# An attention and mixture kernel whose row maxima and query projections are issued one step sooner

## The chip, the cores and the metric

One Trainium2 chip, eight cores, all running the same program on two of the sixteen batches each. The time is that of the slowest core in device microseconds; lower is better. TensorE is called PE in the rows (its weight loads PEld), VectorE DVE, ScalarE ACT, GpSimd POOL, SyncE SP.

## What is computed

Sixteen batches of 256 tokens attend to 1601 context rows with 16 heads of 64 over one shared pair of keys and values; beside it runs a gated feed-forward part, and behind it a mixture of eight experts of which two are taken for each token.

```python
xn, cn = layer_norm(layernorm(x)), layer_norm(context)
q = (xn @ Wq).reshape(b, n, 16, 64).transpose(0, 2, 1, 3) * 64 ** -0.5
k, v = split(cn @ Wkv)                       # 64 columns each, one for all heads
attn = softmax(einsum('bhid,bjd->bhij', q, k))
out = einsum('bhij,bjd->bhid', attn, v).reshape(b, n, 1024) @ Wo
out = out + (silu(gate) * h) @ Wff2          # h, gate = split(xn @ Wff1)
x = x + tanh(g_xattn) * out
# experts: z = layernorm(x); the two largest of softmax(z @ router_w.T), normed, as weights
x = x + tanh(g_ffn) * sum_e(w_e * (gelu(z @ w1[e]) @ w2[e]))
```

## The kernel before

**Rounds and steps.** A core has two batches; a round r takes four heads of one batch (1024 columns of queries), so there are 8 rounds, 4 for each batch. A round has 13 steps (KT), one for each tile of 128 context rows (the last has 65). Step s = 13 r + kt. In step s TensorE issues the first half of the scores of step s + 2 (`ahead`, lines 1388 and 1389: high and low parts of the queries against the keys), one or two side jobs, the weighing of the values of step s (`weigh`, lines 1411, 1413, 1415), the second half of the scores of step s + 2, and the remaining side jobs. ScalarE takes four exponentials of a step's scores (lines 573, 575, 579, 585), VectorE the low part of the first half of the probabilities (line 1028), GpSimd that of the second half (line 764; from step 91 on VectorE does this too, line 1034). Each engine runs its own list in order; semaphores tie them.

**The shift.** The softmax subtracts from each query an estimate of its largest score, as one more row of the low queries (row 64 of QL). For round r it comes from 32 side jobs "max" (8 tiles of queries by 4 chunks of keys): TensorE multiplies 128 queries by some 400 keys (line 1293), VectorE takes the maximum (line 984). Behind the last of them VectorE makes the shift (`group_shift`, lines 802 to 811), and SyncE issues four small transfers mxT to QL (line 414). TensorE waits for them ahead of the first score of the round, which it issues in step kt = 11 of the round before (LAG = 2):

```python
if kt == 0 and u == 0:
    pe.wait_ge(shift_in, 64 * (r + 1))
```

**Side jobs and their places.** `_place_jobs` fixes the step of most side jobs by hand: the queries' projection "q" of round r + 2 in step 6 of round r, the turned keys "t" and keys "kv" of the second batch, its values "v", the feed-forward's second product "ff2", the output projection "wo" and others. `plan` then spreads the maxima: those of round r may stand in a window of 13 steps that ends with step kt = MAX_END of round r - 1, each put where the most loaded of three engines (by a table of loads) grows least, with at most 3 in a step with another side job and at most 4 in others:

```python
window = range(max(0, (r - 1) * KT - PRE), (r - 1) * KT + MAX_END + 1)   # PRE = KT - 1 - MAX_END
```

Ten of the 32 maxima of round 1 are done ahead of step 0 (EARLY); all of round 0's are. A side job uses one of three banks in turn; TensorE waits until the job three before it has been read out. The evacuation of a projection or another non-maximum is done one step after its product: ScalarE writes the high part of the queries (line 480), VectorE the low part (line 796) between the first and the other maxima of its step, and SyncE copies the high part to the other half of the partitions (line 408), which the first maximum of the round that uses them waits for.

**Beside the first steps.** In steps 0 to 3 of round 0 VectorE also takes the statistics of the second batch's context (line 885), behind its maxima of the step; in step 6 it makes a first guess of the reciprocal roots (lines 890, 893). GpSimd works on them in its steps 4 to 9, ahead of that step's low part of the probabilities: in step 4 it waits for the statistics, in step 7 for the guess (lines 706 to 728). In steps 83 to 87 VectorE normalises the first batch's tokens for the experts (lines 903 to 925), and from step 87 on it splits the experts' weights (lines 968, 970).

Of the kernel before, what the change touches and what calls it, by code (L numbers as in the profile page):

```python
# [66 lines left out]
ALONE = NS - KT  # L67
SPLIT_AT = NS - KT - 4
LIFT = 22.0
MAX_END = 8  # L70
PRE = KT - 1 - MAX_END
EARLY = 10
VSPLIT = [(0, 7), (7, KT)]
# [18 lines left out]
def _place_jobs():  # L92
    def at(r, kt, *job):
        FIXED.setdefault(r * KT + kt, []).append(job)

    for r in range(R):
        if r + 1 < R:
            at(r + 1, 2, "otr", r)
        if r + 2 < R:
            at(r, 6, "q", r + 2)  # L100
    for m in range(NK):
        at(1, (1, 4, 8, 11)[m], "t", m)
        at(2, (0, 1, 3, 4)[m], "kv", m)
    for u in range(2):
        at(3, (5, 8)[u], "v", u)

    at(0, 3, "ff2", 0)
    at(0, 7, "ff2", 1)
    at(4, 4, "wo", 0, 0)
    at(4, 7, "wo", 0, 1)  # L110
    at(6, 3, "str", 0)
    at(6, 12, "zt", 0)
    at(7, 1, "lt", 0)
    at(7, 2, "ltr", 0)
    at(7, 10, "cwt", 0)
    at(7, 11, "pick", 0, 0)
    at(7, 12, "pick", 0, 1)

    at(R - 1, 7, "wo", 1, 0)
    FIXED[NS] = [("otr", R - 1), ("wo", 1, 1), ("str", 1), ("pick", 0, 2), ("pick", 0, 3), ("zt", 1), ("lt", 1),  # L120
                 ("ltr", 1), ("cwt", 1), ("pick", 1, 0), ("pick", 1, 1), ("outt", 0), ("pick", 1, 2), ("pick", 1, 3),
                 ("outt", 1)]

_place_jobs()


# [11 lines left out]
def plan():  # L140
# [8 lines left out]
    for r in range(1, R):  # L149
        window = range(max(0, (r - 1) * KT - PRE), (r - 1) * KT + MAX_END + 1)  # L150
        count = dict.fromkeys(window, 0)
# [1411 lines left out]
```

## Time and profile before

| | us |
|---|---|
| median of 3 runs (lowest to highest) | 387.65 (385.39 to 388.03) |
| profiled execution, whole / span of its slowest core | 386.07 / 384.3 |
| spans of the eight cores | 382.1 to 384.3 |
| busy of the slowest core: PE, DVE, ACT, POOL | 345.0, 311.2, 302.4, 139.8 |

The profile is of the slowest core, number 5. A busy time overlaps with others; what counts is what an engine waits for at a given place. In a row of the timeline the start and the duration come first, then engine, line, operation and shapes, and in brackets how long the engine stood idle before and what ended that. Round 0 begins on TensorE at about 50.8 us (its first weighing), round 1 at 92.6, round 7 at 291.4; what follows the rounds is mainly the experts.

### The profile page before, as it was taken

Reading aid. Unit: us, or ns where it says so; the run is one execution under the profiler, and the core shown is the slowest. Engines: PE = TensorE matmul, PEld = TensorE weight load, DVE = VectorE, ACT = ScalarE, POOL = GpSimd, SP = SyncE. Lnnn points to the kernel's source line nnn. Section 1 sums busy time; section 2 is a strip of 40 time slices with the busy share of each in tenths; the row PEclk is TensorE's granted clock in tenths of the full one; section 3 lists DMA queues with packets and bytes.
Section 4 is the critical chain, followed back from the end, with each engine's and each line's share of the span. In section 5 each row is a group of like instructions: output and inputs, shape, how many; then the busy total and the mean of one; then the engine's idle time right before and its main releaser. Section 6 shows DMA issues by size and latency. Waiting matters only on the chain.

```text
span 384.3 us, 9542 instructions; the slowest of 8 cores (382.1 to 384.3 us)
## 1 busy us (share of the span) xinstructions
PE 345.0 (90%) x3802; PEld 276.8 (72%) x3802; DVE 311.2 (81%) x674; ACT 302.4 (79%) x582; POOL 139.8 (36%) x151
## 2 busy tenths in 40 slices
PE   0689799879999999999999999999978899979995
PEld 0455478658887677787788788778756678969894
DVE  4889797666888889988887798898999897677675
ACT  1485757567998998999897799988879989658782
POOL 3307535565667444454444355444440000000000
PEclk9999989898999999999999999999999999999999
DMA  6433391100010011001000100100000000000000
GB/s 173 139 72 113 96 304 41 29 2 1 2 29 3 2 34 42 3 2 30 2 3 2 29 3 2 30 0 3 2 1 2 3 2 2 0 3 0 15 3 15
DMA packets 6585, 11.86 MB, mean 31 GB/s; under 512 B 1290, under 2 KB 4108, under 8 KB 6540
## 3 DMA queue, kind: packets, MB, share of 16 engines
q1 hardware_dynamic: 5196, 6.98, 7.3%
q0 software_dynamic: 1056, 4.19, 3.8%
q8 instruction: 30, 0.49, 0.5%
q14 instruction: 15, 0.12, 0.1%
q10 hardware_dynamic: 288, 0.07, 0.1%
HBM read 8.00 MB, written 0.26 MB: 22 GB/s over the span
## 4 chain that ended last, share of the span: by engine, by line
PE 61%; DVE 15%; ACT 7%; issue 5%; DMA 4%; SPq 3%; DVEq 2%; POOL 2%; POOLq 1%
PE PS L1388 10%; PE PS L1293 9%; PE PS L1389 8%; PE PS L1436 5%; PE PS L1454 5%; PE PS L1411 4%; PE PS L1415 4%; PE PS L1413 4%; DMA QL<-mxT 3%; SPq L414 3%; DVE cm L984 2%; DVE PL L1028 2%; PE PS L1247 2%; DVE w_lo L970 2%; PE PS L1325 2%
## 5 line engine op out<-in xcount | busy, mean ns | idle before, releaser
L984 DVE TENSOR_REDUCE cm<-PS 128x1 f32<-128x400 f32 x224 | 121.0, 569 | 32.5 <-PE PS L1293 30.7
L764 POOL TENSOR_TENSOR PL<-P,PH 128x512 f16<-128x512 f32 (+1 forms) x91 | 106.0, 1165 | 112.8 <-ACT P L585 110.9
L1388 PE MATMUL PS<-QH,K 128*128 128x512 f32 (+1 forms) x208 | 97.2, 467 | 8.6 <-DVE PL L1028 4.7
L1411 PEld LDWEIGHTS PS<-VH,PH 128*128 128x128 f16 (+1 forms) x832 | 75.5, 98 | 26.5 <-issue 16.2
L1411 PE MATMUL PS<-VH,PH 128*128 128x65 f16 (+1 forms) x832 | 89.4, 197 | 5.2 <-DVE PL L1034 2.9
L1413 PE MATMUL PS<-VL,PH 128*128 128x64 f16 (+1 forms) x832 | 88.3, 194 | 0.0
L1415 PE MATMUL PS<-VH,PL 128*128 128x65 f16 (+1 forms) x832 | 88.1, 195 | 0.0
L579 ACT ACTIVATE PH<-PS 128x512 f16<-128x512 f32 (+1 forms) x104 | 62.1, 597 | 27.3 <-PE PS L1389 26.0
L1389 PE MATMUL PS<-QL,K 128*128 128x512 f32 (+1 forms) x208 | 82.8, 398 | 0.0
L1415 PEld LDWEIGHTS PS<-VH,PL 128*128 128x128 f16 (+1 forms) x832 | 77.2, 98 | 0.0
L1413 PEld LDWEIGHTS PS<-VL,PH 128*128 128x128 f16 (+1 forms) x832 | 77.2, 99 | 0.0
L1028 DVE TENSOR_TENSOR PL<-PS,PH 128x512 f16<-128x512 f32 (+1 forms) x104 | 70.7, 680 | 2.3 <-ACT PS L575 1.7
L1293 PE MATMUL PS<-K,QH 128*128 128x400 f32 x224 | 68.8, 357 | 2.5 <-DVE QL L796 0.8
L573 ACT ACTIVATE PH<-PS 128x512 f16<-128x512 f32 (+1 forms) x104 | 62.7, 603 | 9.5 <-PE PS L1389 9.1
L575 ACT ACTIVATE PS<-PS 128x512 f32<-128x512 f32 (+1 forms) x104 | 63.6, 612 | 0.0
L585 ACT ACTIVATE P<-PS 128x512 f32<-128x512 f32 (+1 forms) x104 | 61.8, 594 | 0.0
L1293 PEld LDWEIGHTS PS<-K,QH 128*128 128x128 f32 x224 | 42.2, 190 | 18.3 <-DVE cm L984 3.0
L1388 PEld LDWEIGHTS PS<-QH,K 128*128 128x128 f32 (+1 forms) x208 | 39.0, 187 | 18.1 <-DVE PL L1028 7.2
L1389 PEld LDWEIGHTS PS<-QL,K 128*128 128x128 f32 (+1 forms) x208 | 39.1, 188 | 3.1 <-issue 0.7
L1454 PE MATMUL PS<-QH,w_hi 128*128 128x256 f32 x64 | 18.9, 295 | 2.6 <-DVE QL L1039 2.1
L1436 PE MATMUL PS<-z_hi,w_hi 128*128 128x256 f32 x64 | 19.0, 297 | 0.4 <-ACT P L596 0.4
L1454 PE MATMUL PS<-QH,w_lo 128*128 128x256 f32 x64 | 18.0, 282 | 0.0
(199 smaller groups left out, 516.8 us busy)
## 6 DMA issues: line engine op xcount, KB each, us to landing
w_raw<-w_dram POOLq DMA_DIRECT2D x2, 2048.0 KB, 14.8
QH<-QH SPq DMA_DIRECT2D x8, 256.0 KB, 2.9
K<-K SPq DMA_DIRECT2D x2, 416.0 KB, 4.0
ctx_sb<-ctx_dram SPq DMA_DIRECT2D x3, 256.0 KB, 5.5
ctx_sb<-ctx_dram SPq DMA_DIRECT2D x1, 768.0 KB, 5.1
wq_sb<-Wq_dram SPq DMA_DIRECT2D x1, 512.0 KB, 6.9
w_raw<-Wff_dram SPq DMA_DIRECT2D x1, 512.0 KB, 9.0
wo_sb<-Wo_dram SPq DMA_DIRECT2D x1, 512.0 KB, 10.8
```

The costliest lines, as they stand in the source:

```text
L573: nc.scalar.activation(PH[0:kp, s % PRING, 0:CH], half_bank(s, 0)[0:kp, :], ACT.Exp, scale=SCALE).then_inc(exp_done, 1)
L575: nc.scalar.activation(half_bank(s, 0)[0:kp, :], half_bank(s, 0)[0:kp, :], ACT.Exp, scale=SCALE).then_inc(exp_done, 1)
L579: nc.scalar.activation(PH[0:kp, s % PRING, CH:GC], half_bank(s, 1)[0:kp, :], ACT.Exp, scale=SCALE).then_inc(exp_done, 1)
L764: nc.gpsimd.tensor_tensor(PL[0:kp, s % PRING, CH:GC], P32[0:kp, s % 2, CH:GC], PH[0:kp, s % PRING, CH:GC], ALU.subtract).then_inc(lo_rest, 1)
L984: dve.tensor_reduce(cm[:, m // MC, m % MC:m % MC + 1], bank[:, 0:MCHUNKS[m % MC][1]], AX.X, ALU.max).then_inc(free, 1)
L1028: dve.tensor_tensor(PL[0:kp, s % PRING, 0:CH], half_bank(s, 0)[0:kp, :], PH[0:kp, s % PRING, 0:CH], ALU.subtract).then_inc(lo_dve, 1)
L1293: mm = pe.matmul(bank[:, 0:w], QH[:, col:col + P], K1[r // G][:, c0:c0 + w], start=True, stop=True)
L1388: pe.matmul(bank, K1[b][:, ks], QH[:, c0:c0 + CH], start=True, stop=False)
L1389: pe.matmul(bank, K2[b][:, ks], QL[:, c0:c0 + CH], start=False, stop=True).then_inc(scores_done, 1)
L1411: pe.matmul(O[:, half, o0:o0 + DH + 1], hi, VH[0:kp, b, kt, :], start=(kt == 0 and k == 0), stop=False, skip_group_check=True)
L1413: pe.matmul(O[:, half, o0:o0 + DH], hi, VL[0:kp, b, kt, :], start=False, stop=False, skip_group_check=True)
L1415: mm = pe.matmul(O[:, half, o0:o0 + DH + 1], lo, VH[0:kp, b, kt, :], start=False, stop=(kt == KT - 1), skip_group_check=True)
```

## The change

Three numbers change. The window of each round's maxima ends one step sooner (and begins one step sooner, as PRE follows); the queries' projection moves from step 6 to step 5; the first of the two turned values moves from step 5 of round 3, where a projection now stands, to step 3.

```diff
-MAX_END = 8
+MAX_END = 7
 PRE = KT - 1 - MAX_END
...
         if r + 2 < R:
-            at(r, 6, "q", r + 2)
+            at(r, 5, "q", r + 2)
...
     for u in range(2):
-        at(3, (5, 8)[u], "v", u)
+        at(3, (3, 8)[u], "v", u)
```

No instruction is added or removed. By the planner's own rule the maxima then stand as follows (the window of round 1 is cut off at step 0, so it has 8 steps instead of 9 for 22 maxima):

| step | 0 | 1 | 2 | 3 | 4 | 5 | 6 | 7 | 8 | 9 | 10 | ... | 84 | 85 | 86 | 87 on |
|---|---|---|---|---|---|---|---|---|---|---|---|---|---|---|---|---|
| maxima before | 2 | 1 | 1 | 3 | 3 | 3 | 3 | 3 | 3 | 2 | 2 | | 3 | 3 | 2 | 0 |
| maxima after | 3 | 2 | 2 | 3 | 4 | 3 | 2 | 3 | 3 | 3 | 2 | | 3 | 2 | 0 | 0 |
| other job before | | | | ff2 | | | q | ff2 | | | | | | | | |
| other job after | | | | ff2 | | q | | ff2 | | | | | | | | |

In the rounds between, counts of a step change by one at most, apart from steps 5 and 6 of some rounds, where the queries' projection and the maxima change places.

## Rows read from the trace of the kernel before

**Rows 1.** The page, part 4: the chain that ended last, by engine.
```profile
PE 61%; DVE 15%; ACT 7%; issue 5%; DMA 4%; SPq 3%; DVEq 2%; POOL 2%; POOLq 1%
```

**Rows 2.** Waits, whole span: engine, tile, line <- releaser: us, times, longest.
```profile
DVE cm L984 <- PE PS L1293: 30.7, 50, 2.5
...
PEld PS L1388 <- DMA QL<-mxT: 4.8, 5, 2.3
PE PS L1388 <- DVE PL L1028: 4.7, 9, 2.0
...
PE PS L1388 <- DMA QL<-mxT: 2.5, 4, 1.8
...
PE PS L1411 <- POOL PL L764: 2.2, 2, 1.8
```

**Rows 3.** Timeline, round 0's last maximum to round 1's first score (start, duration, engine, line).
```profile
79.52 0.58 DVE L984 TENSOR_REDUCE cm<-PS 128x1 f32<-128x402 f32 x1 [0.60 <-PE PS L1293]
...
80.93 2.80 SPq L414 DMA_DIRECT2D QL<-mxT  x4
...
86.10 0.19 PEld L1388 LDWEIGHTS PS<-QH,K 128*128 128x128 f32 x1 [2.27 <-DMA QL<-mxT]
86.10 0.50 PE L1388 MATMUL PS<-QH,K 128*128 128x512 f32 x1 [1.78 <-DMA QL<-mxT]
```

**Rows 4.** The chain in order of time: the shift row's landing, start and us.
```profile
83.10 2.95 DMA QL<-mxT
...
185.70 1.75 DMA QL<-mxT
```

**Rows 5.** Timeline, weight loads ahead of a round's first score, two later rounds.
```profile
120.26 0.19 PEld L1388 LDWEIGHTS PS<-QH,K 128*128 128x128 f32 x1 [0.75 <-DMA QL<-mxT]
...
253.13 0.19 PEld L1388 LDWEIGHTS PS<-QH,K 128*128 128x128 f32 x1 [0.65 <-DMA QL<-mxT]
```

**Rows 6.** Timeline of VectorE, round 0: maxima, statistics, root guess, low queries.
```profile
50.98 1.04 DVE L984 TENSOR_REDUCE cm<-PS 128x1 f32<-128x400 f32 x2
51.94 0.86 DVE L885 BATCH_NORM_STATS2 stats<-ctx_sb 128x6 f32<-128x128 f32 x4
...
69.39 0.17 DVE L893 TENSOR_SCALAR kroot<-kroot 128x13 int32<-128x13 int32 x1
...
70.66 1.38 DVE L796 TENSOR_TENSOR QL<-PS,QH 64x512 fp32r<-64x512 f32 x2
```

**Rows 7.** Timeline of GpSimd, round 0, steps 4 and 7.
```profile
60.27 0.22 POOL L706 TENSOR_TENSOR kmean<-stats 128x13 f32<-128x13 f32 x1 [2.74 <-DVE stats L885]
...
69.64 0.21 POOL L722 TENSOR_TENSOR kwork<-kroot 128x13 f32<-128x13 f32 x1 [2.34 <-DVE kroot L893]
...
71.14 1.15 POOL L764 TENSOR_TENSOR PL<-P,PH 128x512 f16<-128x512 f32 x1
```

**Rows 8.** Timeline of TensorE, round 0, second half of step 7's weighing.
```profile
72.34 0.20 PE L1411 MATMUL PS<-VH,PH 128*128 128x65 f16 x1 [1.83 <-POOL PL L764]
```

**Rows 9.** Timeline of VectorE, maxima of steps 85 and 86.
```profile
276.39 1.67 DVE L984 TENSOR_REDUCE cm<-PS 128x1 f32<-128x402 f32 x3
...
279.25 1.05 DVE L984 TENSOR_REDUCE cm<-PS 128x1 f32<-128x400 f32 x2
```

**Rows 10.** Timeline of TensorE, second half of step 86's scores.
```profile
283.31 0.51 PE L1388 MATMUL PS<-QH,K 128*128 128x512 f32 x1 [1.99 <-DVE PL L1028]
```

**Rows 11.** Instructions on the tile zroot: ns least/median/most, first and last start.
```profile
L918 DVE SCALAR_TENSOR_TENSOR zroot<-zvar,zroot x6: 160/161/1070, 275.6 to 338.9; 128x2 f32<-128x2 f32 x6
```

**Rows 12.** Timeline of GpSimd beside the longest of these.
```profile
281.33 1.15 POOL L764 TENSOR_TENSOR PL<-P,PH 128x512 f16<-128x512 f32 x1 [1.70 <-ACT P L585]
```

**Rows 13.** Stretches: us, busy us of PE, PEld, DVE, ACT, POOL, clock, DMA share, GB/s.
```profile
88.00:92.00 4.00, 4.00 (x43) 3.21 (x41) 1.76 (x5) 2.09 (x5) 1.24 (x2) 0.69 0.00 0
```

**Rows 14.** Cores: span and mean granted clock.
```profile
core 5: 384.3 us, clock 0.986
...
core 7: 383.7 us, clock 0.984
```

## What I predict, and how

> **What bounds the kernel now.** I read the chain of waits first: TensorE holds 61% of it, VectorE 15%, the DMA engines 4% and SyncE's queue 3% [rows 1]. So in the middle of the kernel a microsecond counts where TensorE stands still, and the waits by engine say for what: 2.5 us for the transfer of the shift row QL<-mxT (4.8 us in the weight-load queue, five times), 4.7 us for VectorE's low parts of the probabilities, 2.2 us for GpSimd's [rows 2]. The first is what the change goes for. The timeline at the end of round 0 shows its whole course: the last maximum starts on VectorE at 79.52, SyncE issues four small transfers from 80.93 on, and TensorE, which has to have the row before it can start round 1's first score, starts it at 86.10 after 1.78 us of standing still, 2.27 us in its weight loads [rows 3]. The transfer itself takes 2.95 us to land in that round and 1.75 us in a later one [rows 4]. Four later rounds show the same wait, 0.52 to 0.75 us each in the weight loads, the first and the last of them in [rows 5]; the other two boundaries show none.
>
> **The shift row one step sooner.** Last maximum, the reduction over chunks, the transposition and the four issues all move from step 8 to step 7 of each round, as one piece and in the same order on VectorE and SyncE. SyncE's queue also gets the copy of the queries one step sooner, ahead of the shift row as before, so neither passes the other; no wait is added. From the last maximum to the landing are 86.05 - 79.52 = 6.5 us [rows 3, 4], and a step more of room is 2.1 to 2.9 us against a longest wait of 2.27 us, so I take all five waits as gone. A wait costs between what TensorE shows and what its weight loads show, as the loads run ahead of the products: round 0 between 1.78 and 2.27 us, taken as 2.0; the four others between 0.7 us (2.5 less 1.8) and 2.5 us (4.8 less 2.3) [rows 2], taken as 1.9, nearer the loads, since a held load restarts the whole pipeline. Sum: -3.9.
>
> **What the first round pays.** Here nothing can be spread over an earlier step: the 22 maxima that were issued in steps 0 to 8 must go into 0 to 7. By the planner's table VectorE has 1, 2, 3, 3, 4, 4 more behind it after steps 0 to 5 and 3 more after step 6. It is full there: between 50.98 and the next step's work stand two maxima in 1.04 us (0.5 each) and the statistics of the second batch's keys, 0.86 us in each of three steps [rows 6]. GpSimd waits for these statistics until 60.27 and for VectorE's first guess of the roots (line 890, just before 69.39) until 69.64, 2.74 and 2.34 us idle [rows 6, 7]; behind each of these waits stand, on GpSimd's one queue, four small operations and the step's low parts of the probabilities, which end at 71.14 + 1.15 = 72.29 [rows 7]. TensorE is waiting for them: 1.83 us until 72.34 [rows 8]. So lateness of VectorE in steps 0 to 6 passes through GpSimd straight to TensorE. Three maxima more before the statistics: 3 x 0.5 = 1.5 us. And the queries' low part, 1.38 us, stood after the guess (70.66 against 69.39 [rows 6]); taken one step sooner, it is evacuated in step 6 ahead of it. Together +2.9 us at 72.34. Below, this could be nothing, as VectorE itself waited 30.7 us over the span for products to reduce [rows 2] and some of that lies in this round; above, each of the three could hold VectorE until its product comes, up to 2.5 us, the longest such wait [rows 2]: 3 x 2.5 + 1.38 = 8.9. I take 2.9, because the guess is released by VectorE and not by a product. One maximum more stands in step 9, 0.2 us of TensorE at most. After that TensorE has the row in time: it resumes at 72.34 + 2.9 = 75.2, the last maximum starts on VectorE some 2 us later, and 6.5 us on, by 84, the row has landed; the first score, which without its wait would have started at 86.10 - 1.78 = 84.3, is due at 84.3 + 2.9 + 0.2 = 87.4. Round 0 in sum: 2.9 + 0.2 - 2.0 = +1.1.
>
> **The rounds between.** Maxima and queries move together, so in rounds 1 to 5 every step has what its neighbour had; the work of a round is the same and the pace is TensorE's. The step after the queries pays their wait for a bank wherever it stands. Cost: nothing, covered by this one-for-one exchange; the first product of the second batch's values (step 5 to 3) likewise, as its keys are long there. Only the four shorter waits go: -1.9, already counted.
>
> **The end.** After step 86 there are no maxima left, and what was squeezed into the first round is missing here: step 85 has two instead of three, step 86 none instead of two. VectorE sets the pace there: it runs without a gap from 276.39, three maxima in 1.67 us, two more at 279.25 [rows 9], and TensorE waits 1.99 us for it at 283.31 [rows 10]. Three times 0.5 us is -1.5, if VectorE keeps the pace; if ScalarE, busy too, takes it over, nothing. I take 1.5, from the row of TensorE's wait.
>
> The Trainium skill, "SBUF — State Buffer", section "Who interferes with whom", says that a VectorE instruction with two inputs in SBUF and a GpSimd instruction reading SBUF exclude each other for the whole instruction; by it this gain depends on where VectorE's small operations come to lie against GpSimd's. The rows that bear on it: the update of the root takes 0.16 us in the median and 1.07 us once [rows 11], and that once GpSimd's low parts run from 281.33 to 282.48 [rows 12]. Two such meetings more would cost 2 x 0.91 = 1.8 us.
>
> **The clock.** After the wait at 86.10 the granted clock of this core falls: 0.69 in the mean from 88 to 92 us [rows 13], that is, partly at 1.2 instead of 2.4 GHz. This core, 5, ends last at 384.3 us; core 7 ends at 383.7 [rows 14]. Without that stall core 5 may gain more than the others, but then another core ends last, so at most 0.6 counts. I take 0.3, since round 0's longer wait for GpSimd may cost some core the same.
>
> **Sum.** +1.1 - 1.9 - 1.5 - 0.3 = -2.6 us. The profiled execution took 386.07 us (span 384.3): 383.5. The median of the runs shown is 387.65, 1.6 above it: 385.05, forecast 385.0.
>
> **Rivals.**
> - *VectorE's own waiting takes up the extra maxima.* Then TensorE's wait for GpSimd stays at 1.83 us, and -2.0 - 1.9 - 1.5 = -5.4 gives 382.3. For it: VectorE's 30.7 us of waiting for products. Against it: GpSimd is the one that waits for VectorE, twice, in just these steps.
> - *The first window is too short* (ends slower). The extra maxima each hold VectorE until their product comes, and GpSimd's chain is late by up to 8.9 us: 8.9 - 2.0 - 1.9 - 1.5 = +3.5, 391.1. It decides from a delay of 5.4 us on, low parts of step 7 ending after 77.7 instead of 72.29. Against it: only 3 maxima and one subtraction are added.
> - *The meetings of VectorE and GpSimd at the end* cost 1.8 us: 386.8. For it the row of 1.07 us; against it that only one in six of these updates met one. The page named above states this rule.
> - *The change does nothing*: the row comes sooner, but TensorE waits at the same place for VectorE's low parts, as it already does nine times for 4.7 us [rows 2]; only first-round and end effects remain and cancel: 387.5. Against it: what ended TensorE's 1.78 us at 86.10 was the transfer, and VectorE's low parts were done by then [rows 3].
>
> **How the numbers follow.** Likeliest 0.54, with a range of its own of 383.2 to 386.8 (the shorter waits between 0.7 and 2.5, the end between 0 and 1.5); VectorE takes it up 0.24; meetings 0.08; nothing 0.06; first window too short 0.08. About 1% (3.9 us) is what a measurement of this kernel can tell from no change. Below 383.8 lie nearly all of the second case and a small part of the first: 0.28. Above 391.5 lies the upper half of the slower case: 0.05. The rest, 0.67, is within 1%. The range leaves out the slower case and a little at the fast end: 382.2 to 388.0.
>
> **What would show it.** Right: no wait for QL<-mxT at any round's start; the root's guess on VectorE near 72.3 instead of 69.39; TensorE's wait for GpSimd in step 7 of round 0 ending near 75.2; round 1's first score near 87 and not 86.10; TensorE's wait of 1.99 us at step 86 down to about half a microsecond. Wrong: TensorE resuming in step 7 before 73.5 (second case) or after 77.7 (slower case); a new wait for VectorE or for the queries' copy at the first maximum of a round; VectorE's lead of 1.5 us at the end lost before step 91.

## The result, and the profile after

The changed kernel takes 384.47 us (median of eight executions), the kernel before on the same chip 387.42 us. The ratio is 0.9911, 95% interval 0.9882 to 0.9941, that is -3.4 us (-2.3 to -4.6); the medians differ by -2.95. The forecast was 385.0 us, a change of -2.6. One of the eight executions was in the chip's slower state (412.0 us, cores 4 to 7 at a granted clock of 0.83 to 0.90), and the ratio leaves it out.

The page is of core 3 this time; the chain that ended last, by engine:

```profile
PE 69%; DVE 12%; ACT 8%; issue 5%; DVEq 2%; DMA 2%; POOL 2%; POOLq 1%; SPq 0%
```

Against [rows 1] the DMA engines go from 4% to 2% and SyncE's queue from 3% to 0%: the shift row is off the chain. The waits over the whole span, answering [rows 2]:

```profile
POOL kwork L722 <- DVE kroot L893: 5.2, 1, 5.2
...
PE PS L1411 <- POOL PL L764: 4.8, 3, 2.6
PE PS L1388 <- DVE PL L1028: 4.3, 7, 2.0
...
POOL kmean L706 <- DVE stats L885: 3.4, 1, 3.4
```

No wait for QL<-mxT is left, on this core or any other. What grew is GpSimd's wait for VectorE's guess of the roots (2.34 us in [rows 7]) and TensorE's wait for GpSimd's low parts (2.2 us in [rows 2]). VectorE's low parts still cost TensorE 4.3 us. The timeline of core 3 through round 0, rows of VectorE, GpSimd and TensorE in order of time, answering [rows 3, 6, 7, 8]:

```profile
63.16 0.22 POOL L708 TENSOR_TENSOR kvar<-stats 128x13 f32<-128x13 f32 x1
65.61 1.15 POOL L764 TENSOR_TENSOR PL<-P,PH 128x512 f16<-128x512 f32 x1 [2.23 <-ACT PS L575]
66.82 0.20 PE L1411 MATMUL PS<-VH,PH 128*128 128x65 f16 x1 [1.98 <-POOL PL L764]
...
74.15 1.38 DVE L796 TENSOR_TENSOR QL<-PS,QH 64x512 fp32r<-64x512 f32 x2
75.56 0.57 DVE L984 TENSOR_REDUCE cm<-PS 128x1 f32<-128x400 f32 x1
...
76.30 0.18 DVE L893 TENSOR_SCALAR kroot<-kroot 128x13 int32<-128x13 int32 x1
76.55 0.21 POOL L722 TENSOR_TENSOR kwork<-kroot 128x13 f32<-128x13 f32 x1 [5.18 <-DVE kroot L893]
...
78.04 1.15 POOL L764 TENSOR_TENSOR PL<-P,PH 128x512 f16<-128x512 f32 x1
79.25 0.20 PE L1411 MATMUL PS<-VH,PH 128*128 128x65 f16 x1 [2.65 <-POOL PL L764]
...
82.12 2.81 SPq L414 DMA_DIRECT2D QL<-mxT  x4
```

Two things are to be seen. The low queries (L796) now stand ahead of the guess, GpSimd idles 5.18 us for it, and TensorE resumes at 79.25: the chain that the prediction described. And at 65.61 there is one that it did not have: GpSimd's own operation ends at 63.38, and the next starts 2.23 us later. The profile puts that on ScalarE (ACT PS); the experiments show another cause.

Since the cores differ, I count a round from the start of its first weighing (line 1411) to that of the next round, in the timeline of each core. Medians over the eight cores, us:

| | before | window alone | projections alone | after |
|---|---|---|---|---|
| round 0 | 40.6 | 36.9 | 41.2 | 39.5 |
| rounds 1 to 5 | 165.6 | 171.8 | 164.2 | 163.6 |
| rounds 6 and 7, to the last weighing's start | 64.6 | 63.3 | 64.3 | 63.9 |

What follows the last weighing is 61.5 in all four. The metric is the slowest core, and it does not move with the median one:

```profile
core 3: 382.8 us, clock 0.985
core 4: 382.8 us, clock 0.987
core 5: 376.7 us, clock 0.994
```

The other five lie between; in [rows 14] core 5 was the slowest. The same wait in step 7 of round 0 (3.19 us from the start of the first half of the weighing to that of the second, on every core) is followed by a lower granted clock on cores 0, 2 and 4 only. Two stretches behind it:

```profile
core 2: us, PE busy (x) PEld busy (x) DVE busy (x) ACT busy (x) POOL busy (x), PEclk, DMA share, GB/s
...
75.00:80.00 5.00, 4.94 (x25) 4.10 (x26) 1.86 (x5) 1.47 (x3) 3.82 (x11) 0.66 0.01 2
...
core 5: us, PE busy (x) PEld busy (x) DVE busy (x) ACT busy (x) POOL busy (x), PEclk, DMA share, GB/s
...
75.00:80.00 5.00, 5.00 (x65) 4.28 (x64) 3.98 (x10) 3.53 (x8) 4.27 (x9) 1.00 0.01 2
```

Core 2 runs partly at 1.2 GHz (0.66 in the mean) and issues 25 products where core 5 issues 65; its step 7 takes 8.52 us, that of core 5 6.86.

### The profile page after: what moved, and what is told of

Its sections match the earlier page's. It is cut to its first block, busy times and chain, and to the rows that moved or that the text cites. A ratio compares the mean times of both kernels' runs of the same rounds, so it can differ in the third digit from the quotient of the medians.

```text
span 382.8 us, 9542 instructions; the slowest of 8 cores (376.7 to 382.8 us)
## 1 busy us (share of the span) xinstructions
PE 343.7 (90%) x3802; PEld 277.2 (72%) x3802; DVE 309.2 (81%) x674; ACT 301.9 (79%) x582; POOL 139.3 (36%) x151
## 4 chain that ended last, share of the span: by engine, by line
PE 69%; DVE 12%; ACT 8%; issue 5%; DVEq 2%; DMA 2%; POOL 2%; POOLq 1%; SPq 0%
PE PS L1388 12%; PE PS L1389 10%; PE PS L1293 9%; PE PS L1411 5%; PE PS L1436 5%; PE PS L1454 5%; PE PS L1415 5%; PE PS L1413 5%; DVE PL L1028 2%; PE PS L1247 2%; PE PS L1325 2%; DMA ctx_sb<-ctx_dram 2%; POOL PL L764 2%; PE PS L1190 2%; DVE w_lo L970 1%
```

## The experiments

**The shorter window alone**, on the kernel before:

```diff
-MAX_END = 8
+MAX_END = 7
```

> The maxima's window ends one step sooner, the queries' projection stays in step 6 (and the value in step 5). Theory A (the gain is the wait for the shift row, and moving the projections is only needed so that the last maximum isn't queued behind their low part): no wait for QL<-mxT or at most some tenths of a us, rounds 1 to 6 some 1.5 to 2.4 us shorter than before; the low part of the queries (1.38 us) now stands on VectorE ahead of the last maxima of step 7, and the copy of the queries has one step less until the first maximum that uses it, so that a wait for QH<-QH of up to 1 us a round can come up; ratio to before 0.990 to 0.998. Theory B (what counts is where the projections stand): ratio 0.998 to 1.003, with the rounds as long as before.

393.24 us, ratio 1.0142 (1.0102 to 1.0181): slower, which neither expectation had. Round 0 is the shortest of the four in the table, 36.9, so the maxima put ahead of the statistics (two more here, three in the changed kernel) show no cost in its length. The rounds after it pay: step 7 of rounds 1, 2, 3 and 5 takes 4.2 to 4.3 us, before 2.4 to 2.6. The timeline of core 4 at such a step:

```profile
148.66 0.51 SPq L408 DMA_DIRECT2D QH<-QH  x1
...
151.58 0.30 PEld L1293 LDWEIGHTS PS<-K,QH 128*128 128x128 f32 x2 [2.04 <-issue]
151.61 0.61 PE L1293 MATMUL PS<-K,QH 128*128 128x400 f32 x2 [1.64 <-issue]
```

and what the line of the maxima's products waits for over the span, products and weight loads counted each (before: 0.7 us, twice, under "issue"):

```profile
  issue: 16.0, 10
```

The profile names no releaser, but the transfers' list gives the copy of the queries 2.9 us from issue to landing, and 148.66 + 2.9 = 151.56. The first products of the maxima of the round after next, now due a step sooner, stand waiting for that copy: 1.6 us at this place, where the expectation allowed up to 1 us a round. So the window alone loses, and moving the projections with it takes this wait away (0.7 us, twice, in the changed kernel, as before). The slowest core of its four executions stood 4 to 7 us above the median core, with a mean clock of 0.972 to 0.985: some cores have falls of the clock in the rounds after the first, too.

**The projections alone**, on the kernel before (and the values' first product):

```diff
-            at(r, 6, "q", r + 2)
+            at(r, 5, "q", r + 2)
...
-        at(3, (5, 8)[u], "v", u)
+        at(3, (3, 8)[u], "v", u)
```

> Only the queries' projection (step 6 to 5) and the first value (step 5 to 3) are moved, the window of the maxima stays. Theory A: the waits for QL<-mxT stay, some 4.8 us of the weight loads in all, and the guess of the roots on VectorE comes later by about 1.4 us in round 0; ratio 0.998 to 1.006. Theory B: the gain is here, ratio about 0.991 to 0.994, with the rounds 1 to 6 some 2 us shorter.

387.2 us, ratio 0.9991 (0.9962 to 1.0020). Rounds 1 to 5 gain 1.4 although the row is still awaited:

```profile
PEld PS L1388 <- DMA QL<-mxT: 1.8, 4, 0.8
```

That row is of core 4, and less than the 4.8 us of [rows 2]; but step 10 of rounds 1, 2, 3 and 5, in which the row is awaited, gains only 0.2 in sum. So the projections' place has a price of its own. In round 4 step 7, where an output projection (job "wo") stands, falls from 4.79 to 3.86 us, as the queries' projection is no longer its neighbour; step 5, which has it now, rises from 2.12 to 2.97. Over steps 5 to 7 that is -0.47. In the median round 0 gives 0.6 back; its step 7 takes 8.3 to 9.6 us with the low queries ahead of the guess.

**The first round's window as it was**, on the changed kernel:

```diff
-        window = range(max(0, (r - 1) * KT - PRE), (r - 1) * KT + MAX_END + 1)
+        window = range(max(0, (r - 1) * KT - PRE), (r - 1) * KT + MAX_END + 1 + (r == 1))
```

> As the changed kernel, but the window of round 1 alone keeps its last step (0 to 8). Theory A: rounds 1 to 6 are as short as in the changed kernel (some 196.0 us against 198.5 before); round 0 keeps its wait for QL<-mxT (about 2 us), and TensorE's wait for GpSimd in step 7 ends about 1.5 us sooner after the first weighing than in the changed kernel; the two cancel, ratio 0.989 to 0.994. Rival (the first round's wait is most of the gain): ratio 0.996 or more. Rival (the first round pays much more than its wait brings): ratio below 0.988.

387.24 us, ratio 0.9983 (0.9954 to 1.0012): the whole gain is gone, as the first rival had it. Rounds 1 to 5 are as in the changed kernel (163.8), round 0 takes 42.7. The first score of round 1 waits again, here on core 1:

```profile
90.76 0.51 PE L1388 MATMUL PS<-QH,K 128*128 128x512 f32 x1 [1.74 <-DMA QL<-mxT]
```

and step 7 takes 8.3 to 9.8 us, the clock falling on all eight cores and not on three. The second half of step 7 does start sooner (22.2 us after the round's start on an undelayed core, after the change 23.4), but the rest of the round, 19.4 us against 15.0 (means), gives back more. Of these 4.4 us, 1.8 lie in step 10, where the row is awaited, 0.6 in step 9, and 1.4 in the rest of step 7, where the clock falls; why it falls on all cores here is not shown. I had thought that the first round pays for its maxima; the late row costs it about as much as they do (1.8 against 1.9 us, GpSimd's stop in step 4 left out), and the longer steps 7 and 9 come on top.

**The later root steps one step later**, on the changed kernel. GpSimd's three operations that need VectorE's guess leave step 7:

```diff
-                    if s in (4, 5, 6, 7, 8, 9):
-                        second_moments(s - 4)
+                    if s in (4, 5, 6, 8, 9, 10):
+                        second_moments(s - 4 - (s > 6))
```

> The changed kernel with GpSimd's three last operations on the roots one step later each (steps 8, 9, 10 instead of 7, 8, 9), so that GpSimd doesn't wait for VectorE's guess ahead of the low parts of step 7. Theory A (the first round pays through this wait): TensorE's wait of 2.6 us in step 7 goes, and with it the fall of the granted clock that followed it on half of the cores; round 0 is 2 to 3.5 us shorter than in the changed kernel, ratio to before 0.982 to 0.987. Rival (GpSimd's queue is simply too full there and the wait turns up in steps 8 to 10): ratio 0.990 to 0.993 as for the changed kernel.

379.99 us, ratio 0.9802 (0.9774 to 0.9829), a little more than expected. Step 7 falls from 6.86 us (8.5 on three cores) to 4.37 on every core, the second half of its weighing starts 0.38 us after the first instead of 3.19, and behind it no core's clock falls any more in round 0; round 0 is 36.4. The low parts of the probabilities no longer queue behind an operation that waits.

**VectorE's guess ahead of step 6's maxima and low queries**, on the changed kernel, with GpSimd's order left alone:

```diff
+                    if s == 6:
+                        beside(s)
                     maxes = [x for x in JOBS[s] if x[0][0] == "max"]
...
-                    beside(s)
+                    if s != 6:
+                        beside(s)
```

> The changed kernel with VectorE's first guess of the roots put ahead of the maxima and the queries' low part of step 6, nothing else. Theory A (the low part of the queries, 1.38 us, and the maxima ahead of it make the guess late, and TensorE pays it through GpSimd): the guess comes 2 to 3 us sooner, TensorE's wait for GpSimd in step 7 falls from 2.6 to under 1 us, round 0 is 1.4 to 3 us shorter, ratio 0.981 to 0.987. Rival (GpSimd itself is late there, by its small operations): the wait falls by less than 0.5 us, ratio 0.989 to 0.993.

379.65 us, ratio 0.9816 (0.9758 to 0.9873). The page is of core 6:

```profile
POOL kwork L722 <- DVE kroot L893: 2.3, 1, 2.3
PE PS L1414 <- POOL PL L764: 2.3, 2, 2.1
```

Step 7 takes 4.04 to 4.08 us on all cores, round 0 35.5 in the median. So the change is held back by the order of VectorE's list in step 6, through GpSimd: cutting this path at either end takes the wait away. The 2.1 us left on core 6 is in step 4.

**The experts' weights loaded by SyncE**, on the changed kernel, for that stop in step 4. GpSimd issues those two loads (2 MB each) itself, behind step 3; here SyncE does, behind the same wait.

```diff
                 load_ctx(1, 1)
+                sp.wait_ge(shift_in, 64)
+                sp.dma_start(w1_raw[:, :, :], w1.rearrange("e p f -> p e f")).then_inc(experts_in[0], 16)
+                sp.dma_start(w2_raw[:, :, :].rearrange("p e (j d) -> p (e j) d", d=P),
+                             w2.rearrange("e (j p) d -> p (e j) d", p=P)).then_inc(experts_in[1], 16)
...
-                pool.wait_ge(shift_in, 64)
-                nc.gpsimd.dma_start(w1_raw[:, :, :], w1.rearrange("e p f -> p e f")).then_inc(experts_in[0], 16)
...
```

> The changed kernel with the two loads of the experts' weights (2 MB each) issued by SyncE, after the same wait, in place of GpSimd. In the traces so far GpSimd's low part of step 4 starts about 0.75 us after the last packet of these loads wherever this is later than the statistics (all eight cores of the kernel before, hold of 0.6 to 2.8 us; cores 0, 3 and 4 of the changed kernel, 1.6 to 3.4 us), and 0.31 us after its own small operations elsewhere. Theory H (GpSimd is held by its own loads at the first drain behind them): the hold is 0.3 us on all eight cores, whenever the loads end; the slowest core gains 1 to 3 us on the changed kernel, ratio to before 0.983 to 0.990. Rival (the loads' traffic, or VectorE, slows GpSimd, whoever issues them): the holds stay, ratio 0.990 to 0.994.

381.54 us, ratio 0.9859 (0.9818 to 0.9899). GpSimd's timeline on core 4, first after the change, then here:

```profile
60.78 0.22 POOL L708 TENSOR_TENSOR kvar<-stats 128x13 f32<-128x13 f32 x1
64.37 1.15 POOL L764 TENSOR_TENSOR PL<-P,PH 128x512 f16<-128x512 f32 x1 [3.37 <-issue]
```

```profile
60.59 0.22 POOL L708 TENSOR_TENSOR kvar<-stats 128x13 f32<-128x13 f32 x1
60.95 1.16 POOL L764 TENSOR_TENSOR PL<-P,PH 128x512 f16<-128x512 f32 x1
```

The 3.37 us are gone, and on all eight cores the pause is 0.14 us; step 4 takes 2.65 everywhere, where it took 2.83 to 7.33. Issued by SyncE the loads also end sooner, on six cores before the low part starts, and this alone could end the stop. But on core 6 the low part starts at 61.21 and the last packet of the loads ends at 62.30, and in the next run on core 4 at 62.11 and 62.67: the pause is 0.14 us there too. So the stop came with the loads that GpSimd itself issues, and not from ScalarE or from the loads' traffic. The interval of the whole time overlaps with that of the change (0.9882 to 0.9941); the steps, alike on all cores, are the evidence.

**Both of these repairs** (weights by SyncE, roots later); the diff is the sum of the two.

> The roots' last operations one step later (as measured before, ratio 0.980) and the weights' loads issued by SyncE. Theory H: no hold on any core, all cores' round 0 some 35.6 to 36 us, the slowest core 1 to 2 us sooner than with the roots alone, ratio 0.974 to 0.979. Rival: holds on one or two cores as before, ratio 0.978 to 0.983.

378.0 us, ratio 0.9769 (0.9724 to 0.9813), the lowest median of all versions, though its interval overlaps with that of the roots alone. Spans lie within 373.4 to 375.6 us, and round 0 takes 35.5 on seven cores and 36.1 on core 0, whose clock is low until 52.4 us, 1.5 us into the round. From 53 us on the clock is full through it on every core; of core 0:

```profile
53.00:75.00 22.00, 21.32 (x238) 17.34 (x236) 19.25 (x48) 17.20 (x33) 11.17 (x22) 1.00 0.37 99
75.00:95.00 20.00, 19.76 (x270) 16.31 (x269) 16.61 (x32) 18.09 (x36) 15.88 (x24) 1.00 0.01 2
```

**GpSimd without reads at the end**, on the changed kernel: in steps 84 to 90 GpSimd writes zeros in place of its half of the low parts, so that part of the output's precision is left out; its write stays.

```diff
+                    if 84 <= s < ALONE:
+                        nc.gpsimd.memset(PL[0:kp, s % PRING, CH:GC], 0.0).then_inc(lo_rest, 1)
+                        return
```

> The changed kernel, but from step 84 to 90 GpSimd sets the low parts of the second half of the probabilities to zero and doesn't compute them, so that it writes and reads nothing (this part of the output's precision is left out). Theory C (at the end VectorE's small operations with two inputs in SBUF are held while GpSimd's subtraction reads SBUF, and this ate a part of the gain there): the root's update behind the shift takes 0.16 and not 1.07 us, the w_lo subtraction 0.69 and not 1.65, TensorE's wait of 2.0 us at step 85 falls to about 1.1; 1 to 2.5 us less, ratio 0.983 to 0.989. Rival (these are long for another reason, such as the order behind the transposition): 1.07 stays, ratio 0.990 to 0.993.

382.09 us, ratio 0.9864 (0.9813 to 0.9915). First the end after the change, on core 3:

```profile
272.16 1.66 DVE L984 TENSOR_REDUCE cm<-PS 128x1 f32<-128x402 f32 x3
...
275.00 1.05 DVE L984 TENSOR_REDUCE cm<-PS 128x1 f32<-128x400 f32 x2
...
277.08 1.15 POOL L764 TENSOR_TENSOR PL<-P,PH 128x512 f16<-128x512 f32 x1 [1.70 <-ACT P L585]
277.18 1.07 DVE L918 SCALAR_TENSOR_TENSOR zroot<-zvar,zroot 128x2 f32<-128x2 f32 x1
...
279.07 0.65 PE L1388 MATMUL PS<-QH,K 128*128 128x512 f32 x1 [1.98 <-DVE PL L1028]
...
281.30 1.54 DVE L925 TENSOR_SCALAR zn<-x_sb,zmv,zroot 128x128 f32<-128x128 f32 x2
281.34 1.15 POOL L764 TENSOR_TENSOR PL<-P,PH 128x512 f16<-128x512 f32 x1 [3.11 <-ACT P L585]
```

Then, without GpSimd's reads, the instructions on zroot and the wait that went with them:

```profile
L921 DVE SCALAR_TENSOR_TENSOR zroot<-zvar,zroot x6: 160/160/163, 275.0 to 336.3; 128x2 f32<-128x2 f32 x6
L928 DVE TENSOR_SCALAR zn<-x_sb,zmv,zroot x4: 342/344/346, 281.2 to 336.8; 128x128 f32<-128x128 f32 x4
...
PE PS L1391 <- DVE PL L1031: 2.5, 5, 1.1
```

The update of 1.07 us is 0.16, the pair at 281.3 is down from 1.54 to 0.60 us (no single one is above 346 ns), and TensorE's longest wait for VectorE's low parts falls from 2.0 to 1.1 us. Rounds 6 and 7 take 61.6 us on every core, 1.7 us under the least and 2.5 under the most after the change. That VectorE's instructions are long where GpSimd reads beside them is shown; of the 1.7 to 2.5 us some part may come from GpSimd's own instruction, which takes 0.52 us here and not 1.15, and the upper end holds a fall of the clock that some cores have there after the change.

## Why the prediction was right, and where not

The verdict (within 1% of before, most likely faster by under 1%) and the time were met, 0.5 us from the median. Not all of its terms were.

**The shift row: right.** All five waits are gone. Counted from weighing to weighing, the row was awaited at the end of step 10. In round 0 this step falls from 3.86 to 2.05 us (-1.8, predicted -2.0); in rounds 1, 2, 3 and 5 it falls by 0.49, 0.34, 0.39 and 0.34, together -1.6 (predicted -1.9). That a held load restarts the whole pipeline, the reason given for taking 1.9, no run shows.

**The first round: the mechanism right, the size of its terms not.** VectorE's lateness did pass through GpSimd to TensorE, and two experiments that cut that path at either end took the wait away. The second half of step 7's weighing starts 25.2 us after the round's start, before 22.7 (means over cores): +2.5 against +2.9. GpSimd's stop in step 4, which the prediction did not have, is in these figures: 1.1 us before and 0.8 after in the mean, taken as the time by which the two halves of step 4's weighing start more than 0.63 us apart. Without it the medians are 21.4 before, 21.7 with the window alone, 22.3 with the projections alone and 24.3 with both. So the two terms, put at 1.5 and 1.4, bring 0.2 and 0.9 singly and 2.9 together: their sum came out, but "Three maxima more before the statistics: 3 x 0.5 = 1.5 us" failed as a term of its own. (The window alone puts two maxima more ahead of the statistics, and three ahead of the guess.) That VectorE's idle time takes up the maxima, which I had given 0.24, is true for them alone: from the round's start to the guess, the stop left out, VectorE is idle for 3.7 us before and 2.6 with the window alone. The low queries bring the wait back.

What follows this point was mis-sized as well. "One maximum more stands in step 9, 0.2 us of TensorE at most" failed: step 9 is 0.46 us shorter (2.77 to 2.31), as a wait of 0.46 us for VectorE's low parts is gone (core 5 before, at 81.53). From the second half of step 7 to the round's end it is 15.0 us, before 17.8 (means): -2.8, predicted -1.8. So round 0 came out at -0.3 in the mean and -1.1 in the median, not at +1.1, and round 1's first score comes 0.8 us sooner after the round's start (medians), not about 1 us later. Stops and falls of the clock are part of this: on cores without a fall behind step 7, and with the stop left out, round 0 takes 38.1 us before (core 4) and 38.5 after (cores 1 and 6), +0.4.

**The rounds between: the sum right by luck, one step not.** -2.0 against -1.9, but half of it in a round where nothing was forecast. "The step after the queries pays their wait for a bank wherever it stands", the one-for-one exchange that was to cost nothing, failed for round 4, where no row was awaited and yet 0.95 us went: -0.47 in steps 5 to 7, as with the projections alone, and -0.7 in steps 0, 1 and 8, which the window alone gives too, against +0.2 in step 4. In the other four rounds some 0.5 us of the 1.6 that step 10 gained went into other steps.

**The end: too large.** Predicted -1.5, measured -0.8 in the median and -0.9 on the two cores of each kernel whose clock stays up there (63.3 against 64.2). "TensorE's wait of 1.99 us at step 86 down to about half a microsecond" failed: it stands as 1.98 us one step sooner, at 279.07, because the root's update that took 1.07 us moved along with GpSimd's low part; without that meeting it is 1.1. (By the weighings the wait lies in step 87 before and 86 after.) The Trainium skill, "SBUF — State Buffer", section "Who interferes with whom", lets a VectorE instruction with two SBUF inputs and a GpSimd instruction that reads SBUF wait for one another, and not one that only writes. The trace agrees on both: 1.07 us beside the read, and 0.16 beside the write. I had set this rival at two meetings more. The update's meeting was there before and stayed, and one was added on every core, at the two operations of line 925 (1.54 us above), which before met nothing, here on core 5:

```profile
284.28 0.60 DVE L925 TENSOR_SCALAR zn<-x_sb,zmv,zroot 128x128 f32<-128x128 f32 x2
```

But on the cores whose clock stays up there, the w_lo subtraction (line 970) is long twice in steps 84 to 90 before and once after (1.50 to 1.65 us instead of 0.68). The number of long operations is thus the same, and why the gain is 0.9 and not 1.5 stays open.

**The clock: wrong place.** I took 0.3 us as gained since the stall at 86.10 went. That stall is gone with its fall of the clock, which only core 5 had. Behind the longer stop in step 7 the clock falls on three cores and costs 1.7 us there (8.52 against 6.86). It did so before too, on cores 5, 6 and 7 (step 7 takes 7.9 there, 6.2 on core 4), and cores 0 to 3 were at 0.81 from about 61 to 76 us:

```profile
core 5: us, PE busy (x) PEld busy (x) DVE busy (x) ACT busy (x) POOL busy (x), PEclk, DMA share, GB/s
72.00:76.00 4.00, 3.65 (x22) 3.11 (x23) 1.69 (x4) 1.08 (x2) 2.96 (x10) 0.67 0.25 52
...
core 0: us, PE busy (x) PEld busy (x) DVE busy (x) ACT busy (x) POOL busy (x), PEclk, DMA share, GB/s
68.00:72.00 4.00, 4.00 (x48) 3.30 (x46) 3.19 (x9) 3.28 (x7) 0.70 (x4) 0.81 0.01 4
```

So the larger falls of round 0 stood in both kernels. The prediction had named that round 0's longer wait might cost some core its clock, but it read the clock from one core and sized this at 0.3 us.

**What was not in the sum.** GpSimd's stop in step 4 makes the cores differ in that step by 2.2 us before (2.85 to 5.01) and by 4.5 after, where the clock falls behind the two longest stops as well. Before, every core had the stop, 0.6 to 2.8 us; after, three have 1.6 to 3.4 us, and they are the three slowest. So in the two profiled executions the median of the spans falls by 3.4 us (383.3 to 379.9), the slowest by 1.5. Over the executions on record, 26 before and 7 after, the span of the median core falls from 382.7 to 378.4 us and that of the slowest from 385.6 to 382.6 (medians). The forecast came so near the slowest core's -3.0 by luck: a round 0 predicted too dear, and an end and a clock whose gains were put too high, while the cores that set the time had a delay that neither the change nor the prediction touched.

## What to carry to other kernels

A job that is moved earlier in a list can cost nothing by its own length and much by what it now stands ahead of: look for the one instruction behind it that another engine's whole queue waits for, and put that first (here 0.3 us of VectorE's guess, with which the ratio went from 0.9911 to 0.9816, some 3.7 us of the whole kernel). Two moves that look separate can be one: here the window without the projections is 5.9 us slower than the kernel before. And where a program's time is that of the slowest of eight cores, compare the steps core by core before believing a sum that was made on one.

## What the runs showed of the hardware

On GpSimd an arithmetic instruction that came behind its own issues of two 2 MB loads did not start until these had landed. By the packets of that queue, the loads' last one ended at 63.62 us on core 4 after the change, and the low part started at 64.37; on cores 0 and 3 the pairs are 63.18 and 64.47, 64.85 and 65.61. Where the loads had ended 0.7 us or more before GpSimd's own small operations, there was no stop, only a pause of 0.33 us. With SyncE as issuer the pause is 0.14 us on all cores, also where the loads were still running. The profile attributes this time to "issue" on one core and to ScalarE on another. What between the issue and the arithmetic makes GpSimd wait, the runs don't tell apart.

The same stop of TensorE in step 7 (3.19 us from half to half) was followed by a lower granted clock on three cores and not on five; with the first window kept, and with the projections alone, it fell on all eight behind a stop of the same length. What decides that stays open.
